# A cross-network recommender tower on one core: 16 small fields of the first tile looked up by 0/1 matrices, and t tiles loaded from SBUF

## What was changed

The host orders the 39 fields so that 12 tables of 1000 rows and 4 of 1250 come last, and permutes the weights to match. In tile 0 only, GpSimd gathers the 23 fields ahead of them. The 16 tables come in whole (125 partitions by 2176 numbers), with the tile's ids for these fields repeated on 125 partitions. ScalarE turns the ids to floats, VectorE compares them with the row numbers into 0/1 matrices (for each field 125 by 8 or 10 times 128), and TensorE multiplies the tables by them in 136 matmuls, with 16 columns of weights and 128 columns moving. ScalarE copies the outcome to `hot_stage`, and 12 stores take it to `x_rows`. These buffers lie in tiles that are not yet in use. Tiles 1 to 15 gather 39 fields as before. In all tiles and halves, `t_tiles` is loaded from `hidden` in SBUF, without `y_rows`, and ScalarE writes `hidden` again once the four loads of the half before have landed.

```diff
+ROWS_OF = {1000: (125, 8), 1250: (125, 10)}
+HOT_ROWS = 125
+HOT = (1000, 1000, 1000, 1250)
+SIDE = 4
+POOLED = F - SIDE * len(HOT)
+FIRST_PIECES = -(-POOLED * D // P)
+FIRST_LAST = POOLED * D - (FIRST_PIECES - 1) * P
+HOT_AGAIN = max(0, -(-(XROWS - F - POOLED) // SIDE))
+HOT_CHUNKS = [ROWS_OF[v][1] for v in HOT]
+HOT_TABLE_AT = [sum(SIDE * c * D for c in HOT_CHUNKS[:m]) for m in range(len(HOT))]
+HOT_TABLES = sum(SIDE * c * D for c in HOT_CHUNKS)
+HOT_COUNTS = sorted(set(HOT_CHUNKS))
+HOT_COUNT_AT = {c: sum(HOT_COUNTS[:n]) for n, c in enumerate(HOT_COUNTS)}
+HOT_FIELDS = SIDE * len(HOT)
...
+        room = t_tiles[0:HOT_ROWS].rearrange("p h j c -> p (h j c)")
+        hot_tables_sb = room[:, 0:HOT_TABLES]
+        hot_ids_sb = room[:, HOT_TABLES:HOT_TABLES + HOT_FIELDS * P].bitcast(I32)
+        hot_numbers = room[:, HOT_TABLES + HOT_FIELDS * P:HOT_TABLES + 2 * HOT_FIELDS * P]
+        counts_at = HOT_TABLES + 2 * HOT_FIELDS * P
+        hot_counts_sb = room[:, counts_at:counts_at + sum(HOT_COUNTS)]
+        s_room, x_room = (tiles[0:HOT_ROWS].rearrange("p k c -> p (k c)") for tiles in (s_tiles, head_tiles))
+        unit_room = units_flat[0:HOT_ROWS, 4 * BANK:]
+        one_hot = [part[:, 0:SIDE * c * P].rearrange("p (g c b) -> p g c b", g=SIDE, b=P)
+                   for part, c in zip((s_room, x_room, unit_room, s_room), HOT_CHUNKS)]
+        hot_stage = direct0[:, 0:len(HOT) * P]
...
+        hot_count_ps = ps_1[0:HOT_ROWS, 0:sum(HOT_COUNTS)]
+        hot_ps = [ps_0[:, n * BANK:n * BANK + HOT_BATCH * P] for n in range(2)]
...
+        HOT_WRITTEN = 16 * (2 * SIDE + SIDE * -(-HOT_AGAIN // HOT_BATCH) + 1)
...
-        def t_view(i, h, j):
-
-            rows = y_dram[i, h]
-            return bass.AP(rows.tensor, rows.offset + j * COLS, [[RY * COLS, UY], [0, VX], [1, COLS]])
+        def t_view(j):
+            return hidden[j:H1:RY, :].unsqueeze(1).broadcast_to([UY, VX, COLS])
...
             sp.dma_start(ids_ring[:, 0, :], ids[0]).then_inc(first_ids_in, 16)
+            sp.dma_start(hot_counts_sb, hot_counts).then_inc(hot_counts_in, 16)
+            sp.dma_start(hot_ids_sb, bass.AP(hot_ids.tensor, hot_ids.offset, [[0, HOT_ROWS], [1, HOT_FIELDS * P]]))\
+                .then_inc(hot_ids_in, 16)
...
+            def hot_lines(line, count):
+                rows = x_dram[0]
+                return bass.AP(rows.tensor, rows.offset + line * P, [[P, D], [SIDE * D * P, count], [1, P]])
+            def write_hot(batch):
+                first = batch * HOT_BATCH
+                sp.wait_ge(hot_staged, batch + 1)
+                for g in range(SIDE):
+                    rows = hot_stage[g * 32:g * 32 + D].rearrange("d (m b) -> d m b", b=P)
+                    at = (POOLED + first * SIDE + g) * D
+                    sp.dma_start(hot_lines(at, HOT_BATCH), rows[:, first:first + HOT_BATCH, :])\
+                        .then_inc(hot_written, 16)
+                    again = min(HOT_BATCH, HOT_AGAIN - first)
+                    if again > 0:
+                        sp.dma_start(hot_lines(XD + at, again), rows[:, first:first + again, :])\
+                            .then_inc(hot_written, 16)
+            def write_first_x():
+                def to(line, count, lines=P):
+                    return x_dram[0, line:line + (count - 1) * P + lines].rearrange("(t p) b -> p t b", p=lines)
+                whole, whole_again = FIRST_PIECES - 1, POOLED_AGAIN // P
+                sp.wait_ge(x_staged, 1)
+                sp.dma_start(to(0, whole), x_stage[:, 0:whole, :]).then_inc(x_written, 16)
+                sp.dma_start(to(whole * P, 1, FIRST_LAST), x_stage[0:FIRST_LAST, whole:whole + 1, :])\
+                    .then_inc(x_written, 16)
+                sp.dma_start(to(XD, whole_again), x_stage[:, 0:whole_again, :]).then_inc(x_written, 16)
+                rest = POOLED_AGAIN - whole_again * P
+                sp.dma_start(to(XD + whole_again * P, 1, rest), x_stage[0:rest, whole_again:whole_again + 1, :])\
+                    .then_inc(hot_written, 16)
+                sp.wait_ge(hot_written, HOT_WRITTEN)
             def load_x(i, h, last_use=None):
                 written = i * (16 * X_WRITES) + 16 * X_WRITES
                 views = [x_view(i, h, j) for j in range(NX)]
@@ -360,25 +445,19 @@
                     for k in ks:
                         sp.dma_start(s_tiles[:, k, :], views[k]).then_inc(s_loaded[k], 16)
-            def write_y(i, h):
-                to = y_dram[i, h]
+            def load_t(i, h):
                 sp.wait_ge(hidden_ready, 2 * i + h + 1)
-                sp.dma_start(to, hidden[:]).then_inc(y_written[h], 16)
...
                 for j in range(RY):
-                    sp.dma_start(t_tiles[:, h, j, :], views[j]).then_inc(t_loaded[h][j], 16)
...
+            for batch in range(2):
+                write_hot(batch)
+            write_first_x()
             load_x(0, 0)
             load_s(0, 0)
             load_x(0, 1, C0.units)
-            write_y(0, 0)
             load_t(0, 0)
-            write_y(0, 1)
             load_t(0, 1)
...
                 pool.sem_inc(gather_begun, 1)
-                for f in range(F):
+                for f in range(F if i > 0 else POOLED):
...
+                pe.wait_ge(hot_tables_in, 16)
+                for m, chunks in enumerate(HOT_CHUNKS):
+                    pe.wait_ge(hot_formed, SIDE * (m + 1))
+                    out = hot_ps[m // HOT_BATCH][:, m % HOT_BATCH * P:(m % HOT_BATCH + 1) * P]
+                    part = hot_tables_sb[:, HOT_TABLE_AT[m]:HOT_TABLE_AT[m] + SIDE * chunks * D]
+                    part = part.rearrange("p (g c d) -> p g c d", g=SIDE, d=D)
+                    for c in range(chunks):
+                        for g in range(SIDE):
+                            mm = nc.tensor.matmul(out[g * 32:g * 32 + D, :], part[:, g, c, :], one_hot[m][:, g, c, :],
+                                                  start=(c == 0), stop=(c == chunks - 1))
+                    mm.then_inc(hot_taken, 1)
...
+            take_hot()
             pe.wait_ge(consts_in, CONSTS_LANDED)
-            pe.wait_ge(gathered[0], 16 * F)
-            transpose_x(emb[0])
+            pe.wait_ge(gathered[0], 16 * POOLED)
+            transpose_first(emb[0])
...
+            def prepare_hot():
+                act.dma_start(hot_tables_sb, hot_tables).then_inc(hot_tables_in, 16)
+                act.wait_ge(hot_counts_in, 16)
+                nc.scalar.activation(hot_count_ps, hot_counts_sb, ACT.Copy).then_inc(hot_counts_ready, 1)
+                act.wait_ge(hot_ids_in, 16)
+                part = HOT_FIELDS * P // 2
+                for n in range(2):
+                    nc.scalar.activation(hot_numbers[:, n * part:(n + 1) * part], hot_ids_sb[:, n * part:(n + 1) * part],
+                                         ACT.Copy).then_inc(hot_numbers_ready, 1)
+            def stage_hot(batch):
+                act.wait_ge(hot_taken, HOT_BATCH * (batch + 1))
+                for g in range(SIDE):
+                    rows = slice(g * 32, g * 32 + D)
+                    last = nc.scalar.activation(hot_stage[rows, batch * HOT_BATCH * P:(batch + 1) * HOT_BATCH * P],
+                                                hot_ps[batch][rows, :], ACT.Copy)
+                last.then_inc(hot_staged, 1)
...
             def evacuate0(i, turn, tile, h):
-                if not (isinstance(tile, int) and tile == 0):
-                    if h == 0:
-                        act.wait_ge(y_written[1], tile * 16)
-                    else:
-                        act.wait_ge(y_written[0], (tile + 1) * 16)
-                elif h == 1:
-                    act.wait_ge(y_written[0], 16)
+                for j in range(RY):
+                    if h == 1:
+                        act.wait_ge(t_loaded[0][j], (tile + 1) * 16)
+                    elif not (isinstance(tile, int) and tile == 0):
+                        act.wait_ge(t_loaded[1][j], tile * 16)
                 act.wait_ge(plains_used, before(i, turn).plains + C0.plains)
                 nc.scalar.activation(hidden[:], ps_0[0:H1, :], ACT.Relu, bias=b0_sb[0:H1]).then_inc(hidden_ready, 1)
...
+            prepare_hot()
+            stage_hot(0)
             act.wait_ge(consts_in, CONSTS_LANDED)
             nc.scalar.activation(w1_high[:], w1_split_in, ACT.Copy).then_inc(weights_high, 1)
-            stage_x(0)
+            stage_hot(1)
+            stage_first()
...
+                if isinstance(i, int) and i == 1:
+                    act.wait_ge(hot_written, HOT_WRITTEN)
...
+            dve.wait_ge(hot_counts_ready, 1)
+            for m, chunks in enumerate(HOT_CHUNKS):
+                counts = hot_count_ps[:, HOT_COUNT_AT[chunks]:HOT_COUNT_AT[chunks] + chunks]
+                dve.wait_ge(hot_numbers_ready, m // HOT_BATCH + 1)
+                if m == 3:
+                    dve.wait_ge(hot_taken, 1)
+                for g in range(SIDE):
+                    at = (m * SIDE + g) * P
```

(81 more changed lines are left out.)

## What the kernel has to compute

```python
B, F, D = 2048, 39, 16           # rows of the tables: 1000, 1250, 12500 or 125000
e = stack([tbl_f[ids[:, f]] for f in range(39)], axis=1)          # (B, 39, 16)

def cin_layer(h, h0, W, b):
    z = einsum('bhd,bmd->bhmd', h, h0).reshape(B, -1, D)
    return relu(einsum('oc,bcd->bod', W, z) + b[None, :, None])

y0 = cin_layer(e, e, W0, b0)                                      # 128 outputs from 39*39 products
hidden, direct0 = y0[:, :64], y0[:, 64:]
direct1 = cin_layer(hidden, e, W1, b1)                            # 128 outputs from 64*39 products
z = sum(concat([direct0, direct1], axis=1), axis=-1)
h = relu(concat([z, dense_ctx], axis=1) @ W_top1 + b_top1)
y = relu(h @ W_top2 + b_top2) @ W_top3
```

## Baseline

| | before |
|---|---|
| median of 3 runs | 1536.09 us (1534.59 to 1536.12) |
| profiled execution, its own time | 1536.87 us |
| its span in the trace | 1534.9 us |
| TensorE (PE) matmuls busy | 1445.9 us, 94% |
| VectorE (DVE) busy | 1409.7 us, 92% |
| ScalarE (ACT) busy | 546.1 us, 36% |
| GpSimd (POOL) busy | 1035.8 us, 67% |
| DMA moved | 254.53 MB, mean 166 GB/s |

### Profiler output for the unedited kernel

How to read it: one execution, slowest core, us unless ns; L and a number is a source line. 1 busy time by engine, 2 the same in 40 slices (tenths; PEclk the granted TensorE clock), 3 DMA queues, 4 the chain that set the end, 5 groups by cost and what they waited for, 6 DMA issues and landing times.

```text
span 1534.9 us, 14836 instructions
## 1 busy us (share of the span) xinstructions
PE 1445.9 (94%) x4384; PEld 818.7 (53%) x4384; DVE 1409.7 (92%) x1006; ACT 546.1 (36%) x452; POOL 1035.8 (67%) x643
## 2 busy tenths in 40 slices
PE   0189999999999999999999999999999999999999
PEld 0035555555555555555555555555555555555557
DVE  1068999999999999999999999999999999999972
ACT  0022434334333343334233343333233333343346
POOL 7788888888888886798888888885988860000000
PEclk9989999999999999999999999999999999999999
DMA  2478877777777877667768877676667776564500
GB/s 68 107 182 208 196 184 183 184 176 181 184 169 185 195 184 180 176 172 178 183 171 193 191 185 185 157 185 189 173 171 197 183 182 187 161 178 117 151 0 1
DMA packets 105999, 254.53 MB, mean 166 GB/s; under 512 B 19169, under 2 KB 47697, under 8 KB 105962
## 3 DMA queue, kind: packets, MB, share of 16 engines
q1 hardware_dynamic: 85530, 248.83, 62.6%
q0 software_dynamic: 20448, 5.45, 4.5%
HBM read 236.50 MB, written 17.70 MB: 166 GB/s over the span
## 4 chain that ended last, share of the span: by engine, by line
DVE 44%; PE 26%; issue 20%; DMA 5%; POOL 2%; DVEq 1%; SPq 1%; ACT 0%; POOLq 0%; ACTq 0%
DVE unit_ring L778 31%; PE ps L449 16%; DVE low_ring L817 11%; PE ps L459 7%; DMA s_tiles<-x_rows 3%; POOL emb L418 2%; DVE feat_a L862 2%; DMA x_tiles<-x_rows 2%; DVE direct_sums L855 1%; DMA y_rows<-hidden 1%; PE ps L557 0%; PE ps L559 0%; PE ps L558 0%; DVEq L796 0%; PE ps_x L559 0%
## 5 line engine op out<-in xcount | busy, mean ns | idle before, releaser
L418 POOL DMA_INDIRECT emb<-in_tbl,ids_ring x624 | 1026.6, 1645 | 190.1 <-issue 190.1
L449 PE MATMUL ps<-unit_ring,w_sb 128*128 128x512 f32 (+1 forms) x2176 | 986.4, 597 | 27.4 <-DVE unit_ring L778 25.2
L778 DVE TENSOR_TENSOR unit_ring<-s_tiles,t_tiles 128x1024 f32<-128x1024 f32 (+1 forms) x512 | 740.2, 1489 | 0.9 <-DMA s_tiles<-x_rows 0.2
L449 PEld LDWEIGHTS ps<-unit_ring,w_sb 128*128 128x128 f32 (+1 forms) x2176 | 411.7, 191 | 457.6 <-issue 413.2
L637 ACT ACTIVATE high_ring<-unit_ring 128x1536 fp32r<-128x1536 f32 (+1 forms) x256 | 323.8, 1271 | 554.0 <-DVE unit_ring L778 549.3
L817 DVE TENSOR_TENSOR low_ring<-unit_ring,high_ring 128x1536 fp32r<-128x1536 f32 (+1 forms) x256 | 381.4, 1490 | 6.3 <-ACT high_ring L637 6.3
L459 PE MATMUL ps<-high_ring,w_high 128*128 128x512 f32 x640 | 353.7, 553 | 3.6 <-DVE low_ring L817 3.6
L778 DVE TENSOR_TENSOR unit_ring<-x_tiles 117x1536 f32<-117x1536 f32 (+1 forms) x160 | 253.0, 1650 | 70.3 <-DMA x_tiles<-x_rows 70.3
L459 PE MATMUL ps<-low_ring,w_high 128*128 128x512 f32 x640 | 251.9, 394 | 0.0
L459 PE MATMUL ps<-high_ring,w_low 128*128 128x512 f32 x640 | 249.2, 389 | 0.0
L459 PEld LDWEIGHTS ps<-high_ring,w_high 128*128 128x128 f32 x640 | 120.6, 188 | 82.1 <-issue 57.2
(11 more groups left out here) (39 smaller groups left out, 196.8 us busy)
## 6 DMA issues: line engine op xcount, KB each, us to landing
s_tiles<-x_rows SPq DMA_DIRECT2D x160, 512.0 KB, 9.8
x_tiles<-x_rows SPq DMA_DIRECT2D x160, 468.0 KB
t_tiles<-y_rows SPq DMA_DIRECT2D x128, 512.0 KB, 8.1
emb<-in_tbl,ids_ring POOLq DMA_INDIRECT x624
x_rows<-x_stage SPq DMA_DIRECT2D x32, 256.0 KB, 2.4
y_rows<-hidden SPq DMA_DIRECT2D x32, 256.0 KB, 6.7
x_tiles<-in_wt SPq DMA_DIRECT2D x2, 512.0 KB, 7.5
x_rows<-x_stage SPq DMA_DIRECT2D x16, 56.0 KB, 2.0
```

What stands on the lines that cost most here:

```text
L418: nc.gpsimd.indirect_dma_start(out=emb[i % EMBS][:, f * D:(f + 1) * D], out_offset=None, in_=tables[f], in_offset=bass.IndirectOffsetOnAxi ...
L449: mm = nc.tensor.matmul(acc[:, q * BANK:(q + 1) * BANK], weights[:, order.index(pair), :], unit_ring[0:rows, slot, n * len(banks) + at, :] ...
L778: nc.vector.tensor_tensor(out[:, 0:len(unit) * len(banks), :], operand(left, [a for a, _ in unit]), operand(right, [b for _, b in unit]), ...
```

## Timing with the edit

Change in run time: -0.17%.

| | before | after |
|---|---|---|
| median | 1536.33 us (1534.4 to 1539.72, 20 runs) | 1533.57 us (1531.47 to 1539.2, 20 runs) |
| span of the profiled execution | 1534.9 us | 1533.1 us |

The ratio is 0.9983 with a 95% interval of 0.9975 to 0.999. The change makes the kernel faster by 2.8 us; 12.8 us were forecast, so that the time lies above the range of 1516 to 1531 us.

A forecast was written before the change was run, and what follows sets the result against it. TensorE and VectorE were taken to fill 220 to 1460 us unchanged, so only the start could move: loads of x at 48 instead of 59.88 us, 12 us off, perhaps 1 us from t; 1523.5 us, range 1516 to 1531.

The forecast's parts named there:

- the stretch from 220 to 1460 us gives and loses nothing: Steady part: TensorE busy 1236.3 and VectorE 1237.6 of 1240 us, with no work added or removed on either.
- 16 gathers fewer bring the gathers' end from 54 to about 34 us: Start, tile 0 on GpSimd: 23 pooled fields make gathers land 16 x 1.25 = 20 us earlier, near 34 us.
- the lookup ends later and sets the time: Start, tile 0: the lookups take longer than the gathers, ending at about 41 us against near 34.
- the first compare starts at 12 us: Start, VectorE: ids and tables, about 2 MB more, share the engines with constants; 12 us taken for the first compare.
- the compares take 21 us: Start, VectorE: twelve compares of 1024 columns and four of 1280 take about 21 us and end near 33.
- the last 40 matmuls take 8 us: Start, TensorE: last 40 of 136 small matmuls at 0.26 us, up to 10 us, less if faster; done about 41 us.
- the time from the transposes to the loads of x grows from 5.7 to about 7 us: Start, after the lookup: four more stagings and stores stretch 5.7 us to about 7; loads of x at 48.
- Sum: Start: these steps put the loads of x at 48 instead of 59.88 us, 12 us off the path.
- loading t straight from SBUF gives 1 us at the start: t loads: taking 32 stores of hidden out of the queue may give 1 us at the start, nothing in steady part.
- The case against the forecast: t loads reading 16 partitions eight times each exceed 8.1 us, delaying s loads; 1 us per 32 halves, 1556 us; slower 0.05.

## Looking back

### Why the prediction was wrong

The sign was right and the size was not: 12.8 us were forecast and 2.8 came. The main cause is the row count of the new loads. The ids, the tables and the row numbers are each loaded by one DMA of 125 rows, and such a DMA keeps only a part of the 16 DMA engines busy. The first compare, which needs the ids, was forecast for 12 us and began at 26.63; the ids had been usable at 25.47. With the same loads on 128 rows they were usable at 9.28 us and the kernel took 1517.67 us, 15.9 us less than the changed kernel; with the very same bytes cut into a DMA of 112 rows and one of 13 it took 1521.29 us. The busy share of the DMA engines from 5 to 10 us was 0.69 in the changed kernel and 1.04 to 1.05 in these two; the changed kernel reached 0.91 from 10 to 15 us and fell to 0.37 to 0.45 from 18 us on, with the ids still awaited.

The Trainium skill, page "DMA: Bandwidth & Descriptors", section "Why a DMA increments its semaphore by 16 and not by 1", has the rule: a DMA runs on the largest number of engines up to 16 that divides its outermost dimension on both sides. By it 125 rows use 5 engines, 112 and 128 use 16, and 13 use 13. The measurements agree. By the rule, 5 of 16 engines is a share of 0.31 (an estimate from this page's rule). With the constants held back until the new loads had landed, these loads took 0.31 of the engines' time from 5 to 10 us and 0.32 from 10 to 15, and the gathers beside them 0.18 to 0.23; cutting at 112 filled the engines. The page also says that the lowest-numbered engines are taken, so that all three loads would share the same five. No run here shows the numbers of the engines, but the sharing shows: in that same kernel the tables and the ids, in two queues and both issued by 2 us, never took more than those 0.32 together, and the ids moved behind the tables. The 8.8 KB of row numbers, usable only 14.9 us after their issue in the changed kernel, fit that.

Step by step:

- That the stretch from 220 to 1460 us gives and loses nothing: right. TensorE was busy 1236.32 us before and 1235.83 after, and DRAM reads fell from 236.50 to 171.38 MB without moving the time.
- That 16 gathers fewer bring the gathers' end from 54 to about 34 us, and that the lookup ends later and sets the time: right in kind. The last issue of a gather ended 15.6 us earlier (37.0 against 52.6), not 20, as GpSimd began at 8.51 instead of 3.89 us, since its own ids, too, came later.
- **That the first compare starts at 12 us: wrong, and the step that failed.** It let 2 MB more share the engines with the constants and took no account of how few engines a load of 125 rows keeps busy. The first compare began at 26.63 us, 14.6 us late. Issuing the constants only after the new loads, which takes them out of the way, brought it to 20.71 us; 128 rows instead of 125, with the constants in the way, brought it to 10.44.
- That the compares take 21 us: 19.2 measured (16 in a row from 26.63 to 45.9).
- That the last 40 matmuls take 8 us: 3.94 measured (the trace has two records for each, so 80), 0.1 us each instead of the 0.26 us of a transpose of 128 by 128, from which it was taken.
- That the time from the transposes to the loads of x grows from 5.7 to about 7 us: 6.75 measured.
- Sum: the lookup ended at 49.8 instead of 41 us (14.6 late, 1.8 and 4 won back), the loads of x were issued at 56.56 instead of 48, and 3.3 us were gained there instead of 12. That the sign still came out right was in part luck: with compares and small matmuls as long as forecast, a first compare 14.6 us late would have put the loads of x about 2.6 us later than before the change (an estimate, 14.6 less 12). With 128 rows, where the first compare came 1.6 us sooner than forecast, the same two terms helped to make the gain 18.7 us, more than the 12.8 forecast. This gain passes to the end nearly one for one where the lookup was made faster: 19.3 us at the loads and 18.7 at the end with 128 rows, 15.6 and 15.6 with 112 and 13.
- That loading t straight from SBUF gives 1 us at the start: wrong. Alone it gave 1536.62 against 1536.41 us, a ratio of 1.0004 (0.9996 to 1.0013). Taken out of the changed kernel, it left 1531.9 us, 1.7 less than with it, but the two intervals overlap. Holding its first loads back until the x loads had landed gave 1533.24 us, the same as the changed kernel. What it costs at the start, if anything, stays open.
- The case against the forecast, that reads of 16 partitions eight times each make t loads slower and delay the s loads: half of it came. The median from issue to landing of a t load rose from 8.1 to 11.8 us, but the store of `hidden` ahead of it, 6.7 us, was saved. The s loads were not delayed: they landed in 8.3 instead of 9.8 us. From 220 to 1460 us it cost nothing.

### What to carry to other kernels

Before a load on the path is costed by its bytes, look at the outermost count of its access pattern. Two large loads of 125 rows moved at 101 to 138 GB/s with only the gathers beside them. On 128 rows the engines moved 366 GB/s from 5 to 10 us, constants included, and the kernel took 15.9 us less. Where padding isn't possible, cutting at a multiple of 16 gave most of it here (112 and 13 rows, 12.3 us). A DMA share well under 1 while an engine waits for a large load is the sign to look for, and a small load that takes as long as a large one beside it is another.

### What the runs showed of the hardware that was not expected

- Loads of 125 rows with constants behind them also delay what stands beside them. GpSimd's first 19.5 KB of ids, a load of 128 rows issued before them, let it begin gathering at 8.51 us. With the new loads on 128 rows it began at 4.19 us, and with 125 rows but the constants held back at 4.60 us; so it takes both.
- SyncE's issue of one constant took 6.63 us in the changed kernel, and later ones 4.75 us and, two together, 4.59, where most others took 0.4 to 0.7. The same issue took 0.70 us with 128 rows and 0.43 us with 112 and 13: the issuing itself was held up.
- The small matmuls (125 x 16 weights, 128 columns moving, two records each in the trace) ran at two speeds in the same trace: 64 records took 3.61 us from 35.83 and 1.94 us from 40.35, both with a granted clock that reads 1.00 (2.4 GHz); why they differ is open. In the last group, which followed an idle stretch of 3.65 us, 80 records took 3.94 us from 45.94 with a granted clock of 0.58, and of 0.50 (1.2 GHz) from 47.5 us on; at the pace of 1.94 us for 64 it would have been 2.4.
- The first four matmuls of layer 0 took 3.75 us in the kernel before and in the changed one, though the granted clock reads 1.00 from 69 to 79 us in the first and 0.50 from 60 to 70 us in the second. So in these early stretches a reading of 1.00 didn't come with a faster pace, and layer 0 began no slower after the small matmuls.
